# Order of late inputs, context loads and value groups in an eight-core decoder layer

## What was changed

- Late inputs: the four context transfers start when the first weight chunk has landed; the tokens of batches 2 and 3 and the four x transfers are each issued when the one before has landed, between the row shifts (`SP_ORDER`). The second weight chunk waits for the tokens of batch 2.
- Values are multiplied for one group of four heads at a time (`PV:0` to `PV:15`), and the last pair of groups is copied, transposed and divided in two parts, with statistics of their own.
- The distance from the mean is |mean - y| by a scale of -1 with the mean as bias, in place of |y - mean| with a negated mean as bias.
- More matmuls that only fill waits at the end, fewer at the start.
- New lists of steps for all engines. Quantising the context (`cq`) and its maximum (`ctxmax`) stand earlier.

```diff
 V_GROUPS = ((0, 1), (0, 0), (1, 1), (1, 0))
 T1_RING, T0_RING = 4, 4
 
+PARTS_OF_Y = tuple((2 * pair, 2 * pair + 2) for pair in range(2 * B - 1)) + ((4 * B - 2, 4 * B - 1), (4 * B - 1, 4 * B))
+FIRST_LAST_PART = 2 * B - 2
+LAST_PARTS = len(PARTS_OF_Y) - FIRST_LAST_PART
+
 WAVES = {"SS": "SS", "W": "ST", "TT": "TT"}
 
 
 PE_ORDER = """
-keT:0@5 ckv:0@3 q:0:0@6 keT:1@5 k:0:0@2 k:0:1 q:0:1 SS:0:1@4,0 ckv:1@6 SS:2:3@2,4 SS:4:5@0,6 k:1:0@3 k:1:1 veff@5 wS:0:0@4
-M:0@2 wS:0:1@1 wS:0:2@3 wS:0:3@0 q:1:0@2 M:1@6 q:1:1 V:0@6 V:1@7 W:6:0@2,4 W:7:1@6,0 W:8:2@2,4 W:9:3@0,6 W:10:4@2,4
-W:11:5@6,0 ckv:2@4 PV:0@5 PV:1@1 wS:1:0@2 M:2@6 YT:0@5 wS:1:1@7 q:2:0@3 wS:1:2@6 YT:1@1 wS:1:3@0 q:2:1 k:2:0@5 k:2:1 q:3:0@4
-M:3@6 q:3:1 W:12:6@6,2 W:13:7@4,0 W:14:8@2,6 W:15:9@4,0 W:16:10@6,2 PV:2@0 ckv:3@1 W:17:11@4,6 k:3:0@0 k:3:1 wS:2:0@2 M:4@3
-PV:3@7 YT:2@3 wS:2:1@6 ctxmax@4 wS:2:2@5 M:5@0 YT:3@2 xoT@3 wS:2:3@6 V:2@7 W:18:12@4,0 W:19:13@2,6 W:20:14@4,0 W:21:15@6,2
-W:22:16@4,0 PV:4@3 M:6@2 W:23:17@6,0 V:3@3 M:7@0 TT:18:19@6,4 PV:5@2 TT:20:21@6,0 YT:4@4 YT:5@5 TT:22:23@6,2 PV:6@0 YT:6@1
-PV:7@6 YT:7@1
+ckv:0@2 keT:0@0 q:0:0@6 keT:1@4 k:0:0@0 k:0:1 q:0:1 SS:0:1@4,2 SS:2:3@6,0 veff@4 ckv:1@5 V:0@4 SS:4:5@2,6 M:0@1 wS:0:0@0
+wS:0:1@5 k:1:0@4 k:1:1 q:1:0@1 M:1@0 wS:0:2@2 q:1:1 wS:0:3@4 V:1@5 W:6:0@6,2 W:7:1@4,0 W:8:2@2,6 ctxmax@1 ckv:2@0 W:9:3@6,4
+k:2:0@0 V:2@2 k:2:1 ckv:3@1 W:10:4@2,4 W:11:5@0,6 PV:0@5 PV:1 PV:2@4 wS:1:0@3 M:2@0 q:2:0@1 wS:1:1@5 PV:3 wS:1:2@3 YT:0@6
+M:3@7 wS:1:3@0 q:2:1 YT:1@4 V:3@2 k:3:0@5 k:3:1 W:12:6@6,0 W:13:7@4,2 W:14:8@0,6 W:15:9@2,4 W:16:10@6,0 M:4@3 q:3:0@2
+wS:2:0@5 q:3:1 W:17:11@6,0 wS:2:1@5 PV:4@4 PV:5 M:5@7 W:18:12@2,0 wS:2:2@7 wS:2:3@4 xoT@5 YT:2@6 W:19:13@0,2 PV:6@4 PV:7
+W:20:14@6,2 W:21:15@4,0 W:22:16@6,2 PV:8@1 PV:9 M:6@0 W:23:17@4,2 PV:10@0 YT:3@7 YT:4@1 M:7@5 PV:11 TT:18:19@4,6 YT:5@3
+TT:20:21@0,4 TT:22:23@6,2 PV:12@1 PV:13 YT:6@1 PV:14@0 YT:7@7 PV:15@5 YT:8@3
 """.split()
 
 ACT_ORDER = """
-keT:0 ckv:0 keT:1 k:0 q:0 ckv:1 wA:0 k:1 neg:0 veff wS:0:0 wS:0:1 neg:1 wS:0:2 q:1 wS:0:3 V:0 V:1 exp:0 exp:1 exp:2 exp:3
-exp:4 exp:5 wA:1 yT:0 ckv:2 yT:1 neg:2 wS:1:0 wS:1:1 wS:1:2 wS:1:3 q:2 k:2 neg:3 q:3 exp:6 exp:7 own exp:8 exp:9 wA:2 yT:2
-ckv:3 exp:10 exp:11 k:3 neg:4 wS:2:0 yT:3 wS:2:1 neg:5 wS:2:2 wS:2:3 xoT V:2 exp:12 exp:13 dist:0 exp:14 exp:15 exp:16 yT:4
-neg:6 exp:17 V:3 neg:7 cq exp:18 exp:19 yT:5 exp:20 exp:21 dist:1 exp:22 yT:6 exp:23 whole dist:2 yT:7
+ckv:0 keT:0 keT:1 k:0 q:0 veff ckv:1 wA:0 V:0 wS:0:0 neg:0 wS:0:1 k:1 neg:1 wS:0:2 q:1 wS:0:3 V:1 exp:0 exp:1 exp:2 ckv:2 cq
+exp:3 V:2 k:2 ckv:3 exp:4 wA:1 yT:0 exp:5 wS:1:0 neg:2 wS:1:1 yT:1 wS:1:2 wS:1:3 neg:3 q:2 V:3 k:3 exp:6 exp:7 exp:8 wA:2
+exp:9 exp:10 neg:4 wS:2:0 q:3 exp:11 own neg:5 yT:2 wS:2:1 exp:12 wS:2:2 wS:2:3 exp:13 xoT yT:3 dist:0 exp:14 exp:15 exp:16
+yT:4 neg:6 exp:17 neg:7 yT:5 exp:18 dist:1 exp:19 exp:20 exp:21 dist:2 yT:6 exp:22 exp:23 yT:7 yT:8 whole
 """.split()
 
 DVE_ORDER = """
-q:0 k:0:1 max:0 max:1 max:2 max:3 max:4 cmax:0 max:5 cmax:1 cmax:2 cmax:3 cspread wB:0 max:6 max:7 max:8 max:9 wT:0 max:10
-max:11 wO:0 wU:0 norm:0 wC:0 norm:1 wB:1 wT:1 sta:0 max:12 max:13 max:14 wO:1 max:15 max:16 wU:1 wC:1 max:17 own norm:2
-ctxmax norm:3 wB:2 max:18 max:19 max:20 far:0 nrm:0 max:21 wO:2 max:22 max:23 wT:2 wU:2 wC:2 cq sta:1 norm:4 norm:5 far:1
-nrm:1 sta:2 norm:6 gs:6 norm:7 gs:7 sta:3 far:2 nrm:2 nrm:3
+q:0 k:0:1 max:0 max:1 max:2 max:3 max:4 max:5 cmax:0 cmax:1 cmax:2 cmax:3 cspread max:6 wB:0 max:7 ctxmax max:8 cq max:9 wT:0
+max:10 max:11 wO:0 wU:0 wC:0 norm:0 wB:1 wT:1 norm:1 max:12 max:13 max:14 max:15 wO:1 max:16 sta:0 max:17 wU:1 own max:18
+norm:2 wB:2 max:19 wO:2 max:20 wC:1 max:21 wT:2 max:22 max:23 norm:3 norm:4 far:0 sta:1 norm:5 far:1 nrm:0 sta:2 wU:2 wC:2
+nrm:1 far:2 norm:6 gs:6 norm:7 gs:7 norm:8 gs:8 sta:3 nrm:2 end:3 nrm:3
 """.split()
 
 POOL_ORDER = """
-res:0 rs:0 wD:0 res:1 wD:1 wD:2 rs:1 xoT res:2 rs:2 rs:3
+wD:0 res:0 rs:0 xoT wD:1 res:1 rs:1 res:2 wD:2 rs:2 rs:3
 """.split()
 
 SP_ORDER = """
-sh:0 sh:1 sh:2 sh:3 sh:4 sh:5 sh:6 sh:7
+ctx:0 ctx:1 ctx:2 ctx:3 sh:0 sh:1 xT:2 xT:3 x:0 sh:2 sh:3 x:1 bias sh:4 sh:5 x:2 x:3 sh:6 sh:7
 """.split()
 
 
...
+        elif kind == "PV":
+            if banks:
+                use((kind, part_of(n[0])), banks[0], 1)
         elif banks:
             use((kind, *n), banks[0], 1)
...
 HIDDEN = ((0, 4), (4, 6), (6, 8))
 
 HIDDEN_ACT = (("silu", 0), ("silu", 1), ("hi", 0), ("silu", 2), ("hi", 1), ("mid", 0), ("sq", 2), ("mid", 1))
-HIDDEN_DVE = (("h", 0), ("h", 1), ("rest", 0), ("h", 2), ("rest", 1), ("sum", 0), ("sum", 1), ("lo", 1))
+HIDDEN_DVE = (("h", 0), ("h", 1), ("rest", 0), ("sum", 0), ("h", 2), ("rest", 1), ("sum", 1), ("lo", 1))
 HIDDEN_POOL = (("sq", 0), ("sq", 1), ("lo", 0))
 
-HIDDEN_PE = (("hi", 0), ("hi", 1), ("mid", 0), ("whole", 2), ("mid", 1), ("sum", 0), ("sum", 1), ("sq", 2), ("lo", 1), ("lo", 0))
+HIDDEN_PE = (("hi", 0), ("hi", 1), ("mid", 0), ("whole", 2), ("sum", 0), ("sum", 1), ("sq", 2), ("mid", 1), ("lo", 1), ("lo", 0))
 LATE_WEIGHTS = 1
-START_FILL, END_FILL, TAIL_FILL = 12, 11, (8, 6)
+START_FILL, END_FILL, TAIL_FILL = 11, 15, (10, 8)
 
 
...
                     pe.wait_ge(signal, count)
 
+        def of_part(n):
+
+            first, end = PARTS_OF_Y[n]
+            if end - first == 2:
+                return slice(0, 2 * T)
+            ip = V_GROUPS[first % GROUPS][1]
+            return slice(ip * T, (ip + 1) * T)
+
+        def channels_of_part(n):
+            first, end = PARTS_OF_Y[n]
+            m = first % GROUPS // 2
+            if end - first == 2:
+                return slice(2 * m, 2 * m + 2)
+            ip = V_GROUPS[first % GROUPS][1]
+            return slice(2 * m + ip, 2 * m + ip + 1)
+
         tok = lambda b: slice(b * T, (b + 1) * T)
...
-            for n in range(B):
-                sp.dma_start(ctx_sb[:, n], ctx_in[n].rearrange("(k p) n -> p k n", p=P)).then_inc(ld["ctx"], 16)
-            for kind, u in SP_STEPS:
-                b, m = divmod(u, 2)
-                sp.wait_ge(negT_done, u + 1)
-                shift = lambda r, c0, c1: negT[r:HEADS:4, b % 2, c0:c1]
-                for v in range(2):
-                    first = 16 - 16 * v
+            for kind, *at in SP_STEPS:
+                n = at[0] if at else 0
+                if kind == "ctx":
+                    sp.wait_ge(ld["w0"], 16)
+                    sp.dma_start(ctx_sb[:, n], ctx_in[n].rearrange("(k p) n -> p k n", p=P)).then_inc(ld["ctx"], 16)
+                elif kind == "xT":
+                    if n == 2:
+                        sp.wait_ge(shift_second[0], 64)
+                    else:
+                        sp.wait_ge(ld["xT2"], 16)
+                    sp.dma_start(xT[:, :, tok(n)], xT_in[n]).then_inc(ld[f"xT{n}"], 16)
+                elif kind == "x":
+                    sp.wait_ge(*((ld[f"x{n - 1}"], 16) if n else (ld["xT3"], 16)))
+                    sp.dma_start(x_sb[:, 2 * n:2 * n + 2], x[n].rearrange("(q p) c -> p q c", p=P)).then_inc(ld[f"x{n}"], 16)
+                elif kind == "bias":
+                    sp.dma_start(bias_sb[:], bias.to_broadcast([P, C])).then_inc(ld["bias"], 16)
+                elif kind == "sh":
+                    b, m = divmod(n, 2)
+                    sp.wait_ge(negT_done, n + 1)
+                    shift = lambda r, c0, c1: negT[r:HEADS:4, b % 2, c0:c1]
+                    for v in range(2):
+                        first = 16 - 16 * v
+                        if m == 0:
+                            sp.dma_start(q_sb[first:P:32, v, b, 0], shift(v, 0, T)).then_inc(shift_first[b], 16)
+                        else:
+                            sp.dma_start(q_sb[first:P:32, v, b, 1, P:T], shift(2 + v, T, T + P)).then_inc(shift_second[b], 16)
                     if m == 0:
-                        sp.dma_start(q_sb[first:P:32, v, b, 0], shift(v, 0, T)).then_inc(shift_first[b], 16)
-                    else:
-                        sp.dma_start(q_sb[first:P:32, v, b, 1, P:T], shift(2 + v, T, T + P)).then_inc(shift_second[b], 16)
-                if m == 0:
-                    for v in range(2):
-                        sp.dma_start(q_sb[16 - 16 * v:P:32, v, b, 1, 0:P], shift(2 + v, 0, P)).then_inc(shift_second[b], 16)
-                if u == 1:
-                    sp.wait_ge(shift_second[0], 64)
-                    for n in (2, 3):
-                        sp.dma_start(xT[:, :, tok(n)], xT_in[n]).then_inc(ld[f"xT{n}"], 16)
-                    for n in range(B):
-                        sp.dma_start(x_sb[:, 2 * n:2 * n + 2], x[n].rearrange("(q p) c -> p q c", p=P)).then_inc(ld["x"], 16)
-                    sp.dma_start(bias_sb[:], bias.to_broadcast([P, C])).then_inc(ld["bias"], 16)
+                        for v in range(2):
+                            sp.dma_start(q_sb[16 - 16 * v:P:32, v, b, 1, 0:P], shift(2 + v, 0, P)).then_inc(shift_second[b], 16)
...
                 if c == LATE_WEIGHTS:
-                    pool.wait_ge(shift_second[0], 64)
```

(118 more changed lines are left out.)

20 lines of the change are left out of this document (10 added, 10 removed).

## The computation

```python
def attn(x, Wq, Wdkv, Wuk, Wuv, Wo):              # nh = 16, hs = 16, nl = 64
    k_eff = (Wq.T @ Wuk).reshape(nh, hs, nl)
    v_eff = transpose((Wuv.T @ Wo.T).reshape(nl, nh, hs), (1, 0, 2))
    c_kv = x @ Wdkv.T
    q_lat = einsum('bhts,hsl->bhtl', heads(x @ Wq.T), k_eff)
    p = softmax(causal(einsum('bhtl,bkl->bhtk', q_lat, c_kv) / sqrt(hs)))
    return merge(einsum('bhtl,hld->bhtd', einsum('bhtk,bkl->bhtl', p, c_kv), v_eff))

def xattn(x, ctx, bias):                          # q: scale = 448 / max|x| over the whole tensor
    return einsum('bmk,bkn->bmn', fp8_q_dq(x), fp8_q_dq(ctx)) + bias

def ffn(x, w_gate_up, w_proj):                    # H = 1024, ternary weights, groups of 64
    gate, up = split(einsum('bsd,hd->bsh', x, ternary(w_gate_up)))
    return einsum('bsh,dh->bsd', rms_norm(silu(gate) * up), ternary(w_proj))

x = layernorm(x + attn(x, ...))
x = layernorm(x + xattn(x, ctx, mask))
x = layernorm(x + ffn(x, ...))
```

## Baseline

| | before |
|---|---|
| median of 3 runs | 122.49 us (122.16 to 123.47) |
| the profiled execution: time, span of its slowest core | 122.76 us, 120.9 us |
| span of cores 0 to 7 | 114.9, 120.0, 119.9, 115.3, 118.0, 120.9, 115.0, 117.1 us |
| busy, slowest core: PE, DVE, ACT, POOL | 102.0, 89.1, 68.9, 19.9 us |
| chain that ended last | PE 51%, DVE 21%, DMA 16%, issue 5% |
| DVE busy from 78 to 90 us and from 90 to 99.5 us | 10.70 of 12.00 us, 8.96 of 9.50 us |

### One profiled run, no edit

The page is one execution under the profiler, slowest core; times in us unless marked ns, Lnnn a source line. Parts: engine busy times, 40 slices in busy tenths (PEclk is TensorE's granted clock), DMA queues, the critical chain, the costliest instruction groups (busy, mean ns, idle before and its releaser), DMA issues.

```text
span 120.9 us, 3143 instructions; the slowest of 8 cores (114.9 to 120.9 us)
## 1 busy us (share of the span) xinstructions
PE 102.0 (84%) x1281; PEld 64.9 (54%) x1281; DVE 89.1 (74%) x161; ACT 68.9 (57%) x110; POOL 19.9 (16%) x34
## 2 busy tenths in 40 slices
PE   5969988499997899999999989989996736589930
PEld 1346463276573577657656647656654412279820
DVE  5754578572879759988995897979999987534841
ACT  4014301969654697978989957669789601015500
POOL 5301000002000102150000350000264020104621
PEclk9999999769999999999999999999999999999995
DMA  1843998100499790009000036000360000000001
GB/s 46 168 104 89 189 135 243 53 3 2 119 113 271 237 174 12 5 7 173 5 0 0 11 65 114 0 3 8 60 119 0 0 0 0 0 5 0 3 0 43
DMA packets 5517, 7.80 MB, mean 64 GB/s; under 512 B 544, under 2 KB 4608, under 8 KB 5504
## 3 DMA queue, kind: packets, MB, share of 16 engines
q0 software_dynamic: 896, 3.15, 16.3%
q1 hardware_dynamic: 4176, 4.06, 12.1%
q10 hardware_dynamic: 432, 0.39, 1.4%
HBM read 7.41 MB, written 0.13 MB: 62 GB/s over the span
## 4 chain that ended last, share of the span: by engine, by line
PE 51%; DVE 21%; DMA 16%; issue 5%; ACT 2%; POOL 1%; POOLq 0%; DVEq 0%
PE psum L947 9%; DMA w_sb<-in_w_ffn 8%; DMA xT<-in_xT 8%; PE psum L1056 6%; PE psum L951 5%; PE psum L1011 5%; PE psum L930 5%; PE psum L1111 5%; PE psum L1071 3%; PE psum L1004 2%; PE psum L996 2%; PE psum L1019 2%; ACT w_abs L600 2%; PE psum L1065 2%; DVE stats L656 2%
## 5 line engine op out<-in xcount | busy, mean ns | idle before, releaser
L574 ACT ACTIVATE probs<-psum 128x1024 f32<-128x1024 f32 x24 | 24.3, 1021 | 11.1 <-PE psum L962 7.7
L712 DVE TENSOR_REDUCE neg_max<-psum 128x4 f32<-128x1024 f32 x16 | 19.3, 1219 | 4.1 <-PE psum L947 4.0
L947 PE MATMUL psum<-kq 32*128 32x256 f32 x128 | 16.2, 400 | 1.2 <-issue 1.2
L962 PE MATMUL psum<-kq 32*128 32x256 f32 x128 | 16.1, 402 | 0.0
L901 PE MATMUL psum<-group_b 128*128 128x512 bf16 x37 | 10.7, 443 | 1.5 <-DVE group_b L682 1.5
L1056 PE MATMUL psum<-probs,v_aug 128*32 128x256 f32 (+1 forms) x256 | 11.9, 328 | 0.0
L715 DVE TENSOR_REDUCE neg_max<-psum 128x8 f32<-128x1024 f32 x8 | 9.7, 1222 | 2.9 <-PE psum L951 2.9
L947 PEld LDWEIGHTS psum<-kq 32*128 32x128 f32 x128 | 9.6, 184 | 3.1 <-issue 2.8
L930 PE MATMUL psum<-mask_b,ident_b 64*64 64x256 bf16 (+2 forms) x96 | 9.9, 280 | 1.1 <-issue 0.6
L962 PEld LDWEIGHTS psum<-kq 32*128 32x128 f32 x128 | 9.5, 184 | 2.1 <-issue 2.0
L939 PE MATMUL psum<-maskT_b,ident_b 64*64 64x128 bf16 (+2 forms) x96 | 10.1, 281 | 0.2 <-ACT probs L574 0.2
(11 more groups left out here) (150 smaller groups left out, 194.2 us busy)
## 6 DMA issues: line engine op xcount, KB each, us to landing
w_sb<-in_w_ffn POOLq DMA_DIRECT2D x3, 512.0 KB, 9.8
w_sb<-w_delta POOLq DMA_DIRECT2D x3, 512.0 KB, 4.6
xT<-in_xT SPq DMA_DIRECT2D x4, 256.0 KB, 5.6
ctx_sb<-in_ctx SPq DMA_DIRECT2D x4, 256.0 KB, 9.4
x_sb<-in_x SPq DMA_DIRECT2D x4, 256.0 KB, 9.3
w_third<-in_w_third SPq DMA_DIRECT2D x1, 320.0 KB, 3.5
wqT<-in_w_query SPq DMA_DIRECT2D x2, 128.0 KB, 5.4
kq<-negT SPq DMA_DIRECT2D x16, 2.0 KB
```

The lines of the kernel that those rows point to most:

```text
L574: nc.scalar.activation(dst, src, ACT.Exp, scale=SCALE).then_inc(exp_done, 1)
L712: nc.vector.tensor_reduce(to, src.rearrange("p (j v t) -> p j v t", j=2, v=2), AX_X, ALU.max, negate=True).then_inc(max_done, 1)
L947: ins = nc.tensor.matmul(bank(k + j)[:, T * v:T * (v + 1)], q_sb[rows, v, b, m, P:T], k_sb[rows, v, b, m], start=False, stop=True, skip_gr ...
L962: ins = nc.tensor.matmul(bank(k + j)[:, T * v:T * (v + 1)], k_sb[rows, v, b, m, 0:P], q_sb[rows, v, b, m], start=False, stop=True, skip_gr ...
```

## On the chip

The edit saved 1.4% of the run time.

| | before | after |
|---|---|---|
| median of 20 runs | 122.19 us (121.38 to 125.57) | 121.52 us (119.80 to 123.96) |
| ratio after to before | | 0.986, 95% interval 0.983 to 0.989 |
| the profiled execution: time, span of its slowest core | 122.76 us, 120.9 us | 121.75 us, 120.0 us |
| spans of cores 0 to 7 | 114.9, 120.0, 119.9, 115.3, 118.0, 120.9, 115.0, 117.1 us | 118.6, 115.8, 115.5, 120.0, 118.1, 115.9, 116.0, 119.2 us |
| busy, slowest core: PE, DVE, ACT, POOL | 102.0, 89.1, 68.9, 19.9 us | 104.3, 87.8, 69.3, 19.5 us |

The kernel is 1.4% faster, where 5% was forecast. (The ratio leaves out slow runs, those in which one die is over 1% behind the other at a lower clock or which are over 1.5% above the kernel's fastest, and the medians do not, so it is not their quotient; 11 of the 20 runs after are such, the profiled one among them.)

The account below looks back on a forecast made before the run. The prediction took a late transfer to bound the start on the slowest core, TensorE the middle and VectorE the end of attention. 122.5 - 4.4 - 2.0 = 116.1 us; it predicted 116.0 us, range 112.8 to 120.3 us.

Parts of the forecast that it names:

- The late first chunk: Start, slowest core: the first weight chunk's 9.94 us transfer sets the time; holding the context transfers gains about 4.4 us.
- its strongest rival: Late context holds up VectorE, late second chunk ScalarE, each 3 us or more: 124 us; slower by over 1% given 0.07.
- the spans of the two cores compared: Slowest core and core 0, 120.9 and 114.9 us: said to differ by about the 4.36 us lost to the late chunk.
- In the middle the order brings nothing: Middle of the kernel: TensorE is full on every core, so the order of its work alone gains nothing.
- the second chunk just fits: Middle: later inputs one at a time delay the second weight chunk by one transfer, expected to just fit.
- its own first step: Start: the first weight chunk lands late; holding the four context transfers until it has landed gains about 4.4 us.
- The last batch in two parts is even: End of attention: two parts add VectorE instructions but shorten the wait behind the last exponential; taken as even.
- longer fillers fit if the clock stays up: TensorE's waits: the longer fillers fit in them provided its clock stays up; no time of their own given.
- Taking the quantising out of the end of attention: End of attention, VectorE without a gap: moving 2.04 us of context quantising to an idle stretch gains 2 us.

## Afterwards

### Why the prediction was wrong

It said 116.0 us (112.8 to 120.3 us) and faster; measured were 121.52 us and a ratio of 0.986. The direction held, the size did not: 1.4% in place of 5%.

**Main cause.** The gain was there at the start and was given back. With the context held behind the first weight chunk and one row maximum moved ahead of the context's, and nothing else of the change, the kernel took 118.11 us against 121.29 us before; the whole change took 120.23 us on the same chip. By these medians the hold is worth 3.2 us, and the rest of the change costs 2.1 us; the first kernel ran only four times, so the sizes are rough. What takes the gain back is a transfer that the new order of inputs made late (batch 3's tokens, 8.23 us beside the second weight chunk, 3.4 us without it), and a fall of TensorE's clock in the last value products.

- *The late first chunk costs 4.4 us on the path, and holding the context gives them back.* Mechanism right, size nearly: the chunk takes 7.3 instead of 9.9 us, the first exponential of the slowest core comes at 27.43 instead of 30.97 us, and 3.2 us are left at the end where only one maximum is moved with it. The hold by itself does not give them: with the context held and VectorE's list left as it was, the kernel took 124.70 us, as a row maximum stood behind a context that landed at 23.3 us. That is the way to 124 us that the prediction named as its strongest rival, and the new list avoids it. One reading was off: the spans of the two cores compared differ by 6.0 us and not by about 4.36 us, since core 5 lost another 1.8 us near 39 us, most of it in a gap of 1.22 us for which the profile shows no wait. The Trainium skill says in "Trainium Kernel Development and Optimization", section Key Constraints, that transfers issued from SyncE, ScalarE and GpSimd run on the same 16 DMA engines and interleave; the chunk (GpSimd's) that gets faster when the context (SyncE's) stays away agrees with that.
- *In the middle the order brings nothing, and the second chunk just fits.* This is the step that failed. The change wants the tokens of batch 3 at 35 us, where the kernel before used them at 54 to 60 us, and starts the second chunk at the moment at which it starts these tokens. On some cores they then take 6 to 9 us instead of 3.4 us, TensorE waits at 37 us, and goes on at half clock (granted clock 0.50 from 38 to 40 us): spans of 118.6 to 120.0 us where they took 7.6 to 8.7 us, beside 115.5 us of a core that had them in time. At 6.2 to 6.6 us they cost little, 115.5 to 116.0 us. With the chunk started after them the transfer takes 3.4 us and the kernel 119.37 us, 2.1 us under the kernel before on the same chip, where the whole change was 1.1 us under it on another. But no wait for the tokens at all (the products of batch 3 reading batch 2's) still took 119.91 us, 1.5 us under the kernel before beside it; so this step is not all that was missed. The prediction looked at what the chunk waits for, and not at what the chunk slows down, though its own first step was just that collision.
- *The last batch in two parts is even, and longer fillers fit if the clock stays up.* The condition failed, the clock does not stay up. At full clock the parts are even: the last maximum comes 6.33 us behind the last exponential in two parts and 6.42 us in one. But in two parts TensorE has one more wait, of 0.65 us, between the last two groups of value products, and on about one core in six it is at half clock from there on: 16 value products take 1.51 instead of 0.86 us, 15 fillers 5.16 instead of 3.40 us, and the core ends 2 to 3 us late. As the slowest of eight cores counts, 23 of 31 runs of the changed kernel have such a core, and in 12 it is the slowest one. Eleven fillers don't mend that (121.03 us); with one part again, and the chunk behind the tokens, no such core was left in 48 and the kernel took 119.08 us, 2.6 us under the kernel before beside it. That the second part brings the fall is likely by this and not settled. The fall itself is not new: with the held context and one maximum moved it comes 4 us later, behind the value products and the spread, in fillers, and costs nothing that shows.
- *Taking the quantising out of the end of attention brings 2 us more.* Nearly right by itself: with VectorE's 2.04 us put back at the end of attention the median core took 1.5 us more (VectorE was not quite without a gap there, it was busy for 10.70 of 12 us). But the new lists spend it again. A core that waits for no transfer and keeps its clock took 115.0 us before and 115.7 us after: from the first exponential to the eighteenth it needs 48.35 instead of 47.57 us, from there to the spread of the largest value 18.99 instead of 19.12 us (in it a new wait of 0.8 us for a division that stands behind a residual of GpSimd), and from the spread to the end 21.5 instead of 21.3 us. Which word of the new order costs the 0.8 us in the middle was not tried.

What stays open: core 4 of the changed kernel's profile ended at 118.1 us for another reason. It waits 2.01 us for its first tokens, behind eleven fillers at the start in place of twelve, and is at a granted clock of 0.58 from 8 to 12 us; a core of the second profile of this kernel does the same (1.9 us, clock 0.60, 118.0 us). Whether the twelfth filler would help was not tried. Why the tokens of batch 3 are slow on some cores only is not shown either: the chunk is issued 0.5 us behind them on core 2 as on core 3, and lands by 34.3 us on core 2 and at 37.4 us on core 3. Nor is it settled how much each of the costs counts. They overlap, since only the slowest core is timed, and the differences between 119.1, 119.4 and 119.8 us lie within the intervals.

### What to carry to other kernels

When a transfer is held back so that another lands in time, list what runs beside the next ones too, with the time at which each is wanted: the collision moves to the next pair that is released by one event. When a list of steps is part of the change, look in each engine's list for a step that waits for the held input and stands ahead of a step of the main path; one word of VectorE's list made the difference between 124.7 and 118.1 us here. On eight cores a cost that one core in six has is in most runs (23 of 31 here).

### What was not expected of the hardware

- A core that is at half clock in the last value products is 2 to 3 us late, one that falls to it 4 to 6 us later loses nothing that shows: with the held context and one maximum moved a core at a mean clock of 0.971 ended at 114.5 us, in the changed kernel one at 0.961 at 118.6 us. Whether a core falls differs between the cores of one execution: of two that ran the same list 0.43 us apart up to 87 us one fell and one did not.
- The 256 KB of a batch's tokens took 2.8 to 3.7 us when the second weight chunk did not run beside them, and 6.2 to 8.8 us beside it on some cores; others of the same execution, with the chunk issued at the same distance, did not wait for them.
